# Attention with the pairs of heads in one pipeline, and changed buffers in the feed-forward part

### What is the reference?

```python
x = x + attn(layernorm(x))           # x: (4, 1024, 512), 16 heads of 128
x = x + ffn(layernorm(x))

def attn(x):
    q = rmsnorm((x @ wq).reshape(b, s, H, DK), q_norm_w)
    latent = x @ w_kv_down                        # 128 wide
    k = concat([rope(latent @ w_k_rope), latent @ w_k_nope])
    q, k = concat([rope(q[..., :64]), q[..., 64:]]), rmsnorm(k, k_norm_w)
    attn = softmax(causal(q @ k.T / sqrt(128)))
    return (attn @ (latent @ wv)) @ wo

def ffn(x):                                       # the residual is x itself
    h = rmsnorm(x, norm_w)
    topk_w, topk_ids = top_k(softmax(h @ router_w.T), 4)   # weights are normalised
    routed = sum_k(topk_w[k] * (silu(h @ w1g[id_k]) * (h @ w1u[id_k])) @ w2[id_k])
    return x + routed + (silu(h @ sg) * (h @ su)) @ sd
```

### What was edited?

In attention all 32 pairs (4 batches of 8) become one pipeline. Each of 16 softmax steps of a pair also carries its part of the next pair's projections and transposes, by tables of steps; the value and output products of a pair end in the first steps of the next. The layer norm of the next batch runs inside the last pair of this one. Projections get a PSUM bank of their own, values and outputs share one, the scores keep the two slots. The probabilities are turned one step after they are normalised (before: two) and have two buffers (before: three); the keys get two. The projected tile is copied to SBUF and squared by one instruction of ScalarE, and VectorE sums the squares; query rows are scaled by their RMS norm before the rotation, so the maximum needs no scaling and the exponential no scale.

In `ffn_tokens` the table entries of all 8 groups have a buffer each, the token numbers are scattered without a copy, and the low part of the shared weights is made in eight pieces, one per group. In `shared_and_combine` the gathered rows have four buffers instead of two.

```diff
-    LAST_STEP = STEPS + 6
-    LAST_HEAD = TB + 2
+    PV_AT = {4 * g + 2 * h + 3: (g, h) for g in range(TB // GQ) for h in range(2)}
+    OUT_AT = {8: 0, 10: 1, 12: 2, 14: 3, 15: 4, 16: 5, 18: 6, 19: 7}
+    PROJECT = {"plain": [1, 3, 5, 7, 9, 11, 13, 14], "norm": [3, 5, 7, 8, 10, 11, 13, 14]}
+    TURN = {"plain": [4, 6, 8, 10, 12, 14, 17, 18], "norm": [6, 8, 10, 11, 13, 14, 17, 18]}
+    STATS_AT, XN_AT = {2: 1, 5: 2, 8: 3, 13: 4}, {3: 1, 6: 2, 9: 3, 14: 4}
...
-        probs = sb("at_probs", [P, 3, S], F32)
+        probs = sb("at_probs", [P, 2, S], F32)
...
-        pv = ps("at_pv", [P, GQ * P])
-        out_ps = ps("at_out_ps", [P, BANK])
+        qk_ps = ps("at_qk_ps", [P, BANK])
+        sum_ps = ps("at_sum_ps", [P, BANK])
...
# ScalarE
-                            for k in range(4):
-                                last = nc.scalar.activation(squares[:, k, :],
-                                                            banks("qk", u)[:, k * DK:(k + 1) * DK],
-                                                            ACT.Square, accum_out=sums[:, u, k:k + 1])
-                            last.then_inc(summed, 1)
+                        nc.scalar.activation(qk[:, i % 2].rearrange("p h d -> p (h d)"), qk_ps[:], ACT.Copy)
+                        nc.scalar.activation(squares[:].rearrange("p h d -> p (h d)"), qk_ps[:], ACT.Square) \
+                            .then_inc(squared, 1)
...
# VectorE, order of one step
+                for u in range(steps_in(kind)):
+                    for d, t, place in outputs_before(kind, u):
...
+                            low(pT_lo[:, h, there, cols], turn[:, w % 2, 0:len(blocks), :], pT_hi[:, h, there, cols],
+                                turn_lo)
+                    if runs_softmax(kind):
+                        normalise(STEPS * r + u, u)
+                    if scored(kind, u):
...
+                        nc.vector.tensor_reduce(shift[:, s % 2:s % 2 + 1], slot[:, s % 2, 0:width], AXIS_X, ALU.max,
+                                                negate=True).then_inc(max_ready, 1)
...
+                        for h in range(2):
+                            nc.vector.scalar_tensor_tensor(out=qk[:, i % 2, h, :], in0=qk[:, i % 2, h, :],
+                                                           scalar=rstd[:, i, h:h + 1], in1=q_norm[:], op0=ALU.mult,
+                                                           op1=ALU.mult)
...
+                        nc.vector.tensor_reduce(sums[:, i, :], squares[:], AXIS_X, ALU.add).then_inc(summed, 1)
...
# TensorE, order of one step
+                for u in range(steps_in(kind)):
+                    values_down(u)
+                    turn_probs(u)
+                    scores(u)
+                    turn_heads(u)
+                    latents(u)
+                    outputs(u)
+                    project(u)
+                    values(u)
+                    turn_rows(u)
...
# ffn_tokens
-        entry_u = sb("entry_u", [P, 2, GT * K], U32)
+        entry_u = sb("entry_u", [P, G, GT * K], U32)
...
-                if not isinstance(i, int) or i >= 1:
-                    dve.wait_ge(scattered[b], 16 * GT * K * i)
...
# shared_and_combine
-        rows = sb("rows", [P, 2, K, D])
+        rows = sb("rows", [P, GT, K, D])
```

More of the change, by code:

```diff
@@ L151, in attention, with step_of @@
     GROUPS = STEPS // GQ
-    LAST_STEP = STEPS + 6
-    LAST_HEAD = TB + 2
[L155 to L168, removed]
+    ROUNDS = B * PAIRS
+    SPLIT = GQ * P
+    def step_of(s):
+        group = s // GQ
+        return group // 2, group % 2, GQ * (group // 2) + s % GQ
@@ L170, in chunks @@
     def chunks(t):
         return [range(a, min(a + GT, t + 1)) for a in range(0, t + 1, GT)]
[L175 to L186, removed]
@@ new lines, in attention, with style @@
+    OUT_AT = {8: 0, 10: 1, 12: 2, 14: 3, 15: 4, 16: 5, 18: 6, 19: 7}
+    PROJECT = {"plain": [1, 3, 5, 7, 9, 11, 13, 14], "norm": [3, 5, 7, 8, 10, 11, 13, 14]}
+    TURN = {"plain": [4, 6, 8, 10, 12, 14, 17, 18], "norm": [6, 8, 10, 11, 13, 14, 17, 18]}
+    STATS_AT, XN_AT = {2: 1, 5: 2, 8: 3, 13: 4}, {3: 1, 6: 2, 9: 3, 14: 4}
+    ROWS_AT = {0: 0, 1: 1, 4: 2, 5: 3, 7: 4, 8: 5, 10: 6, 11: 7}
+    LATENT_AT, VALUE_AT = {2: 0, 6: 1, 9: 2, 12: 3}, {3: 0, 7: 1, 10: 2, 13: 3}
+    LAST_STEP = 20
+    def style(kind):
+        return "norm" if kind in ("before", "last") else "plain"
@@ new lines, in runs_softmax, with follows, heads_next, steps_in @@
+    def runs_softmax(kind):
+        return kind not in ("before", "after")
+    def follows(kind):
+        return kind not in ("before", "first")
+    def heads_next(kind):
+        return kind not in ("final", "after")
+    def steps_in(kind):
+        return LAST_STEP - STEPS + 1 if kind == "after" else STEPS
+    def owned(kind, u):
+        own = [(0, u)] if runs_softmax(kind) else []
+        return ([(-1, u + STEPS)] if follows(kind) else []) + own
+    def softmax_turn(kind, u):
+        return [(d, x - 1) for d, x in owned(kind, u) if 0 <= x - 1 < STEPS]
@@ new lines, in head_turns, with projections, norm_at, pairs_at @@
+    def head_turns(kind, u):
+        before = [(0, i) for i in (6, 7) if TURN["plain"][i] - STEPS == u and kind not in ("before", "after")]
+        return before + [(1, i) for i in range(6) if heads_next(kind) and TURN[style(kind)][i] == u]
+    def projections(kind, u):
+        return [i for i in range(TB) if heads_next(kind) and PROJECT[style(kind)][i] == u]
+    def norm_at(kind, u, table):
+        return [table[u]] if style(kind) == "norm" and u in table else []
+    def pairs_at(kind, u, table):
+        return ([0] if kind == "before" and u == 0 else []) + norm_at(kind, u, table)
@@ new lines, in outputs_at, with values_at, outputs_before, values_before @@
+    def outputs_at(kind, u):
+        return [(d, t) for d, x in owned(kind, u) for t in [OUT_AT.get(x)] if t is not None]
+    def values_at(kind, u):
+        return [(d,) + PV_AT[x] for d, x in owned(kind, u) if x in PV_AT]
+    def outputs_before(kind, u):
+        if u > 0:
+            return [(d, t, sum_at[kind]["out", d, t]) for d, t in outputs_at(kind, u - 1)]
+        return [(-1, OUT_AT[STEPS - 1], -2)] if follows(kind) else []
+    def values_before(kind, u):
+        if u > 0:
+            return [(d, g, h, sum_at[kind]["pv", d, g, h]) for d, g, h in values_at(kind, u - 1)]
+        return [(-1,) + PV_AT[STEPS - 1] + (-1,)] if follows(kind) else []
@@ new lines, in projected_before, with scored, turn_places @@
+    def projected_before(kind, u):
+        if u > 1:
+            return [(1, i) for i in projections(kind, u - 2)]
+        return [(0, TB - 1)] if u == 0 and kind not in ("before", "after") else []
+    def scored(kind, u):
+        return runs_softmax(kind) if u + 1 < STEPS else heads_next(kind)
+    def turn_places(kind):
+        at = {}
+        for u in range(steps_in(kind)):
+            for d, s in softmax_turn(kind, u):
+                for c in range(len(chunks(step_of(s)[2]))):
+                    at["probs", d, s, c] = len(at)
+            for d, i in head_turns(kind, u):
+                at["head", d, i] = len(at)
+            for i in norm_at(kind, u, ROWS_AT):
+                at["norm", i] = len(at)
+        return at
@@ new lines, in sum_places @@
+    def sum_places(kind):
+        at = {}
+        for u in range(steps_in(kind)):
+            for d, t in outputs_at(kind, u):
+                at["out", d, t] = len(at)
+            for d, g, h in values_at(kind, u):
+                at["pv", d, g, h] = len(at)
+        return at
+    KINDS = ("before", "first", "plain", "last", "final", "after")
+    turn_at = {kind: turn_places(kind) for kind in KINDS}
+    sum_at = {kind: sum_places(kind) for kind in KINDS}
+    TURNS, NORM_TURNS = len(turn_at["plain"]), len(turn_at["last"]) - len(turn_at["plain"])
@@ new lines, in attention, with turn_base @@
+    FIRST_TURNS = len(turn_at["before"]) + len(turn_at["first"])
+    SUMS, FIRST_SUMS = len(sum_at["plain"]), len(sum_at["first"])
+    assert TURNS % 2 == 0 and NORM_TURNS % 2 == 0 and FIRST_TURNS % 2 == 0 and len(turn_at["before"]) % 2 == 0
+    def turn_base(kind, b, r):
+        if kind == "before":
+            return 0
+        if kind == "first":
+            return len(turn_at["before"])
+        if kind == "after":
+            return turn_base("final", B - 1, ROUNDS - 1) + len(turn_at["final"])
+        return FIRST_TURNS - TURNS + TURNS * r + NORM_TURNS * b
@@ new lines, in sum_base, with all_rounds, middle @@
+    def sum_base(kind, r):
+        return 0 if kind == "first" else FIRST_SUMS - SUMS + SUMS * r
+    def all_rounds(eng, body):
+        body("before", -1, 0, 1)
+        body("first", 0, 0, 0)
+        def middle(b):
+            with eng.Fori(0, (PAIRS - 2) // 2) as i:
+                for odd in (1, 0):
+                    body("plain", PAIRS * b + 2 * i + (1 if odd else 2), b, odd)
+        with eng.Fori(0, B - 1) as b:
+            middle(b)
```

(227 more changed lines are left out.)

628 lines of the change are left out of this document (263 added, 365 removed).

### What does the profiler show before the change?

How to read it: one execution, slowest core, us unless ns; L and a number is a source line. 1 busy time by engine, 2 the same in 40 slices (tenths; PEclk the granted TensorE clock), 3 DMA queues, 4 the chain that set the end, 5 groups by cost and what they waited for, 6 DMA issues and landing times. The chain is left out here.

```text
span 4276.6 us, 75426 instructions
## 1 busy us (share of the span) xinstructions
PE 3507.1 (82%) x21158; PEld 3016.2 (71%) x21159; DVE 2795.9 (65%) x6910; ACT 1784.5 (42%) x5413; POOL 1116.8 (26%) x1676
## 2 busy tenths in 40 slices
PE   2798888789888789889788888943199999998887
PEld 1687887578788678878677787832177787786775
DVE  3677777687777678778767877866344444444555
ACT  3455555455555355455455555522133333332111
POOL 1111110101111010110011011027666666541444
PEclk6799999899999789999989999965599999998998
DMA  7101011100101110010101001057254545443554
GB/s 291 43 22 44 22 34 40 56 23 22 44 22 36 59 35 22 22 44 22 56 30 44 22 22 44 10 165 105 48 176 163 189 166 192 163 142 111 170 174 138
DMA packets 114882, 345.81 MB, mean 81 GB/s; under 512 B 16560, under 2 KB 16944, under 8 KB 109520
## 3 DMA queue, kind: packets, MB, share of 16 engines
q1 hardware_dynamic: 55312, 199.51, 14.9%
q0 software_dynamic: 31808, 94.60, 7.1%
q10 hardware_dynamic: 27648, 50.34, 3.1%
HBM read 249.43 MB, written 94.96 MB: 81 GB/s over the span
## 5 line engine op out<-in xcount | busy, mean ns | idle before, releaser
L397 POOL TENSOR_TENSOR at_sums_eps<-at_sums,at_att_eps 128x4 f32<-128x4 f32 x256 | 53.5, 209 | 2061.6 <-ACT at_squares L439 2061.6
L462 ACT ACTIVATE at_probs<-at_slot,at_shift,at_rstd 128x128 f32<-128x128 f32 (+7 forms) x512 | 426.3, 833 | 280.5 <-DVE at_shift L581 274.3
L410 ACT ACTIVATE at_pT_hi<-at_turn 128x512 fp32r<-128x512 f32 (+3 forms) x768 | 350.5, 494 | 418.7 <-PE at_turn L753 416.8
L753 PE MATMUL at_turn<-at_ident,at_probs 128*128 128x128 f32 x2304 | 370.4, 289 | 161.2 <-DVE at_probs L592 155.1
L439 ACT ACTIVATE at_squares<-at_slot 128x128 f32<-128x128 f32 x1024 | 268.9, 277 | 482.8 <-PE at_slot L45 482.8
L491 DVE TENSOR_TENSOR at_pT_lo<-at_turn,at_pT_hi 128x512 fp32r<-128x512 f32 (+3 forms) x768 | 401.9, 551 | 53.7 <-ACT at_pT_hi L410 48.7
L753 PEld LDWEIGHTS at_turn<-at_ident,at_probs 128*128 128x128 f32 x2304 | 257.2, 145 | 190.5 <-issue 166.6
L578 DVE TENSOR_REDUCE at_row_max<-at_slot 128x1 f32<-128x128 f32 (+7 forms) x512 | 384.0, 750 | 10.0 <-PE at_slot L685 9.5
L43 PE MATMUL at_pv<-at_pT_hi,at_lat_hi 128*128 128x256 f32 (+1 forms) x1280 | 369.2, 288 | 3.3 <-DVE at_oT_lo L491 3.0
L44 PE MATMUL at_pv<-at_pT_lo,at_lat_hi 128*128 128x256 f32 (+1 forms) x1280 | 363.5, 284 | 0.0
L45 PE MATMUL at_pv<-at_pT_hi,at_lat_lo 128*128 128x256 f32 (+1 forms) x1280 | 362.3, 283 | 0.0
(11 more groups left out here) (272 smaller groups left out, 10012.6 us busy)
## 6 DMA issues: line engine op xcount, KB each, us to landing
ex_w_raw<-in_w SPq DMA_DIRECT2D x32, 1536.0 KB, 7.9
scratch_y<-ex_y ACTq DMA_DIRECT2D x160, 256.0 KB
at_wqk_hi<-scratch_w_hi SPq DMA_DIRECT2D x32, 640.0 KB, 3.9
at_wqk_lo<-scratch_w_lo SPq DMA_DIRECT2D x32, 640.0 KB, 5.1
at_wvo_hi<-scratch_w_hi SPq DMA_DIRECT2D x32, 512.0 KB, 3.6
at_wvo_lo<-scratch_w_lo SPq DMA_DIRECT2D x32, 512.0 KB, 4.4
pw_raw<-in_attn_w SPq DMA_DIRECT2D x8, 1280.0 KB, 7.7
at_x_in<-in_x SPq DMA_DIRECT2D x4, 2048.0 KB, 10.9
```

Source lines behind the costliest of these rows:

```text
L410: nc.scalar.activation(dst, src, ACT.Copy, **more).then_inc(signal, 1)
L462: nc.scalar.activation(probs[:, u % 3, 0:width], banks("scores", u)[:, 0:width], ACT.Exp, bias=shift[:, u % 2:u % 2 + 1], scale=rstd[:, t, ...
L753: last = nc.tensor.transpose(turn[:, w % 2, k - blocks[0], :], probs[:, (u - 2) % 3, k * P:(k + 1) * P], ident[:])
```

### How fast was the old version?

| what | before |
|---|---|
| median of 3 runs | 4275.44 us (4270.06 to 4277.11) |
| profiled execution, its own time | 4278.23 us |
| its span in the profile | 4276.6 us |
| TensorE busy | 3507.1 us (82%) |
| VectorE busy | 2795.9 us (65%) |
| ScalarE busy | 1784.5 us (42%) |
| GpSimd busy | 1116.8 us (26%) |

### What was predicted before the run?

The prediction took TensorE and VectorE to bound attention by turns. Gains of 128 us (pairs), 105 (normalisation), 20 (routing) and 15 (combine) sum to 268 us, giving 4007 us, taken as 4030 for unseen stalls; range 3920 to 4180 us.

### Did it help?

The kernel now needs 1.8% less time.

The changed kernel takes 4196.47 us (median of 4 runs, 4196.09 to 4197.93) against 4273.11 us before (4 runs): a ratio of 0.9821, 95% interval 0.9804 to 0.9838. That is 77 us or 1.8% less, where 245 us less were forecast; it lies above the forecast range of 3920 to 4180 us.

The account below looks back on a forecast made before the run.

Parts of the forecast that it names:

- 74 us per pair: Attention: a pair of heads, 78 us before, would take 74 us, from 66 to 67 us of engine work plus handshakes.
- a tenth for handshakes: Attention: allowance on top of the 66 to 67 us that both engines need per pair, giving 74 us.
- the 128 us forecast: Attention: 32 pairs, each 4 us shorter, would gain 128 us.
- the pair's edge and its half clock: Attention: TensorE's slow start of each pair, at about half clock, would go once the next pair's projections lie among softmax steps.
- a slower end: Attention: handshakes at each of 16 steps would make 5.3 us a step, 85 us per pair, 4350 us in all; chance 0.08.
- stalls that it couldn't see: Whole kernel: allowance for in-order stalls, raising the forecast from 4007 to 4030 us.
- 51 us before each batch: Attention: normalisation takes 51 us per batch; three of four move into the previous batch's last pair, 16 us remaining: 105 us gained.
- 20 us forecast: Routing: VectorE's 36.5 us of waits for scattered entries go; 20 us counted, as GpSimd still issues every scatter.
- 15 us forecast: Combine: of TensorE's 33.1 us of waits, 15 us counted as gained by two further row buffers.

### Why was the prediction wrong?

The time fell by 77 us and not by 245 us, because attention gave 27 us where 233 were forecast; most of the gain that there is, 55 us, came from the combine.

**The main cause.** Values and outputs had a PSUM bank each and now share one. In step 15 of a pair the changed schedule puts an output product and, right behind it, a value product into this bank, and VectorE empties the bank only at the head of its next step. TensorE stands 3.86 us there in each pair (6.2 to 7.9 us at a loop's end), and most of its next products start 0.21 us apart instead of 0.12, at a granted clock of 0.74. With the output products moved to steps without value products, and the same work, the kernel took 3983.7 us, 0.929 of the kernel before (4289 us in the same series) instead of 0.982, and an ordinary pair 69.7 us away from the loop's end instead of 77 to 78.

**The failed step: 74 us per pair.** The prediction took TensorE's 67 and VectorE's 66 us per pair and added a tenth for handshakes. The changed kernel took 79.1 us on average, no less than before (78.8), so the 128 us forecast from this became a loss of 8 in the 28 ordinary pairs. The engines' work was sized rightly: VectorE is busy 64 us per pair, and with the conflict gone TensorE is busy 67.3 of 69.7 us at full clock, and the pairs take 71.9 us on average. So the forecast that the pair's edge and its half clock go failed as well, and for the same reason: the hole sits at the new edge. What the allowance missed is a wait that the diff's tables show: step 15 is in the table of outputs and in that of values, and both write one bank. The prediction named the two probability buffers, the lag and the projection bank as the way to a slower end, and put 23 us on stalls that it couldn't see; the bank of values and outputs it didn't name.

**The second part of it: the loop's end.** The loop now holds two pairs, where it held one. At its end engines stand still for nothing that the profile shows. With the loop over the middle pairs written out, the changed kernel took 0.975 of before instead of 0.982, about 32 us less.

**The layer norm.** Forecast were 51 us before each batch, of which 16 would stay. The pairs that lead into the next batch were 43 us longer than the others (121.4 against 78.8) and still are 25 us longer (104.1 against 79.1): 52 us gained in three batches and not 105. The 51 us also held the start and the end of attention. With the output products moved, these pairs took 94.0 us, 22 more than the others, so the 16 that should stay were too few in any case. The end of attention became 23 us longer; by the schedule the last pair's softmax steps, which ran close together before, are now spread like those of any pair, but no run tested that.

**Routing: 20 us forecast, 2 measured.** VectorE's 36.5 us of waits for the scattered entries are gone, and the stage's length hardly moved. Back to back, GpSimd issues a scatter every 1.26 us, and behind 16 of them the next group's scale (the kernel after, GpSimd's timeline):

```profile
2871.28 0.96 POOL L1026 DMA_INDIRECT scratch_table<-ft_token,ft_entry_u  x1 [0.30 <-issue]
2872.55 0.96 POOL L1026 DMA_INDIRECT scratch_table<-ft_token,ft_entry_u  x1 [0.30 <-issue]
2873.53 0.21 POOL L1019 TENSOR_TENSOR ft_sums_eps<-ft_sums,ft_ffn_eps 128x4 f32<-128x4 f32 x1
2873.82 1.04 POOL L1021 TENSOR_TENSOR ft_rms<-ft_sums_eps,ft_minus_half 128x4 f32<-128x4 f32 x1
```

That makes some 20 us a group of GpSimd's own, in order, before and after. But the groups start 20 to 32 us apart, and GpSimd is busy 169 of the stage's 302 us. The time that it stands at the scatters for nothing that the profile shows grew from 42.6 us (at most 6.3 at once) to 57.0 us (at most 19.1). So a part of VectorE's wait may have moved to GpSimd; what sets the stage's length stays open, and no run tested it. In later runs, too, nothing was gained: there the stage took 324 us with the old routing code and 330 and 335 us with the new.

**The combine: 15 us forecast, 55 measured.** The mechanism was right and the term too small, because it counted only part of TensorE's 33 us of waits for one line. The kernel before with the four row buffers alone took 55 us less (0.988 of it), and its last stage 296 us instead of 352. The waits that went were VectorE's 50.5 us for gathered rows and TensorE's 33.1 us; ScalarE, which waits for VectorE's sums before its next activation, waited 136.8 us instead of 176.8. The forecast had left out the wait for the rows themselves.

### What carries over to other kernels?

When two kinds of product share one PSUM bank, lay their steps side by side, and look where in its program the engine that empties the bank does so. Here one use right behind another in the same step cost 3.86 us, the consumer's remaining work in that step; outputs in two steps in a row cost 1.1 us; and a step with 2 us of other products between its two uses cost nothing that the trace names. Busy time per pair tells how short a pair can get (67 of 69.7 us here), not how long it takes; before adding a flat tenth, look for the one buffer with a single copy. And a wait that vanishes on one engine need not shorten the stage: VectorE's 36.5 us in the routing went, and the stage lost 2.

### What did the runs show of the hardware?

The end of a long loop has a price. In the changed kernel's attention VectorE's additions stood 27.7 us for nothing that the profile shows; with the loop over the middle pairs written out it was 5.8 us of idle time in all (groups, 300 to 2700 us, of the written-out kernel):

```profile
L628 DVE TENSOR_TENSOR at_acc<-at_sum_ps,at_acc 128x512 f32<-128x512 f32 x238 | 161.9, 680 | 5.8 <-issue 4.8 <-PE at_sum_ps L45 0.6
```

With the conflict gone but the loop kept, TensorE stood 3.7 to 4.2 us at ten such places. The profile also has DMA queues that it calls instruction. Their packets and megabytes in the whole run, in the kernel before (a loop of one pair), in the changed kernel and with the loop written out:

```profile
q8 instruction: 52, 0.85, 0.1%
q14 instruction: 62, 0.51, 0.0%
...
q8 instruction: 164, 2.69, 0.3%
q14 instruction: 156, 1.28, 0.1%
...
q8 instruction: 146, 2.39, 0.2%
q14 instruction: 123, 1.01, 0.1%
```

In the changed kernel five of these transfers fall into the 10 us round one loop's end (386 to 396 us), and none into the 10 us round the next pair's start, which is no loop's end (465 to 475 us); with the loop written out there is none from 386 to 396 us either. So instructions are brought in where the engines stand; that the engines stand for them fits this, but no run separates it. The Trainium skill (Advanced Engine Details and Errata, section ISA Cache) describes an instruction cache of only two lines of 256 instructions each for an engine, and a larger one for TensorE. That section says nothing of loops; the runs show only that the stall sits at the loop's end and goes when the loop goes, and whether that cache is the cause no run here shows.
